# Gated pass of a graph network: two reorderings, one on ScalarE (turned attributes and batch sums) and one on TensorE (fold and next sums)

## The diff under test

TensorE runs `fold_halves` of a batch behind `sum_up` of the next batch's first step, where it ran ahead of it. ScalarE runs `place_eaT` of the step ahead of `keep_sums` and `copy_self`, where it ran behind them.

```diff
                             if 0 <= i - 5 < NQ:
                                 make_msg(i - 5)
+                            if 0 <= i - 6 < NQ:
+                                sum_up(i - 6)
                             if i > 7 and (i - 7) % PAIRS == PAIRS - 1:
                                 fold_halves((i - 7) // PAIRS)
-                            if 0 <= i - 6 < NQ:
-                                sum_up(i - 6)
...
                         for i in range(NQ + 7):
+                            if i < NQ:
+                                place_eaT(i)
                             if i > 7 and (i - 7) % PAIRS == PAIRS - 1:
                                 keep_sums((i - 7) // PAIRS)
                             if i - 1 in SELF_AT:
                                 copy_self(act, SELF_AT[i - 1])
-                            if i < NQ:
-                                place_eaT(i)
```

## What the kernel has to compute

```python
msg_in = jnp.concatenate([h[src], h[dst], e], axis=-1)          # e: 64 attributes of an edge
messages = jax.nn.silu(msg_in @ w1 + b1) @ w2 + b2
gates = jax.nn.sigmoid(msg_in @ wg + bg)
messages = messages * gates
agg = jax.ops.segment_sum(messages, dst, num_segments=n)
deg = jax.ops.segment_sum(jnp.ones((dst.shape[0],), h.dtype), dst, num_segments=n)
agg = agg / jnp.maximum(deg, 1.0)[:, None]
h_new = jax.nn.silu(jnp.concatenate([h, agg], axis=-1) @ wu + bu)
```

## The kernel as it stood

| | value |
|---|---|
| median of the runs | 2082.38 us |
| profiled execution, own time / span | 2084.78 us / 2082.9 us |
| TensorE matmuls, share of the span busy | 86% |
| TensorE weight loads | 67% |
| VectorE | 68% |
| ScalarE | 44% |
| GpSimd | 46% |

### Its profile

The page is one execution under the profiler, slowest core; times in us unless marked ns, Lnnn a source line. Parts: engine busy times, 40 slices in busy tenths (PEclk is TensorE's granted clock), DMA queues, the critical chain, the costliest instruction groups (busy, mean ns, idle before and its releaser), DMA issues. The chain is left out here.

```text
span 2082.9 us, 42888 instructions
## 1 busy us (share of the span) xinstructions
PE 1784.7 (86%) x13651; PEld 1386.1 (67%) x13651; DVE 1406.4 (68%) x4288; ACT 906.8 (44%) x2492; POOL 967.7 (46%) x998
## 2 busy tenths in 40 slices
PE   5799999999999737888575999995499999299996
PEld 4688888888888614444464788775468887266664
DVE  5677777777777487888657766646676765644566
ACT  2566666666666364565311544432044443411100
POOL 3766666666666020000056777736477776300000
PEclk9899999999999967999866999996599999699998
DMA  6977777777777101222182211115421111344542
GB/s 191 269 217 220 222 238 227 224 235 234 242 227 228 40 4 54 107 107 106 60 199 63 65 42 42 43 29 161 92 65 43 42 43 42 115 164 159 201 169 85
DMA packets 145066, 276.85 MB, mean 133 GB/s; under 512 B 28295, under 2 KB 88333, under 8 KB 141556
## 3 DMA queue, kind: packets, MB, share of 16 engines
q1 hardware_dynamic: 104526, 191.58, 28.2%
q0 software_dynamic: 35456, 79.88, 13.8%
q10 hardware_dynamic: 4854, 2.55, 0.5%
HBM read 228.82 MB, written 45.08 MB: 132 GB/s over the span
## 5 line engine op out<-in xcount | busy, mean ns | idle before, releaser
L1004 POOL DMA_INDIRECT gated_rows<-p_tab,src_idx x416 | 417.0, 1002 | 230.0 <-DVE gated_pre L1202 144.1
L1396 POOL DMA_INDIRECT ring<-table,src_idx x384 | 382.4, 996 | 149.0 <-issue 92.6
L2110 PE MATMUL bank<-counts,mean_xs 128*128 128x416 bf16 (+2 forms) x1350 | 219.1, 321 | 31.8 <-DVE mean_xs L1716 31.8
L1202 DVE TENSOR_TENSOR gated_pre<-bank,gated_rows 128x512 f32<-128x512 f32 x208 | 143.1, 688 | 147.7 <-PE bank L1045 147.1
L1045 PE MATMUL bank<-gated_wide_q,gated_comb 128*128 128x256 f32 x832 | 217.0, 384 | 0.0
L1527 ACT COPY attention_counts<-bank 128x475 f32 (+1 forms) x224 | 127.2, 568 | 176.5 <-PE bank L1551 153.7
L2110 PEld LDWEIGHTS bank<-counts,mean_xs 128*128 128x128 bf16 x1350 | 126.0, 97 | 115.7 <-issue 33.8
L1562 PEld LDWEIGHTS bank<-attention_counts,h_sb 128*128 128x128 f32 x900 | 158.1, 191 | 62.8 <-ACT attention_counts L1527 3.8
L1119 ACT ACTIVATE gated_sig<-gated_pre 128x512 f32<-128x512 f32 x208 | 131.2, 631 | 156.4 <-DVE gated_pre L1202 155.6
L1562 PE MATMUL bank<-attention_counts,h_sb 128*128 128x232 f32 (+1 forms) x900 | 192.4, 341 | 2.2 <-DVE attention_counts L1619 1.7
L1551 PE MATMUL bank<-attention_wide_b,scratch 128*128 128x400 f32 x448 | 190.3, 507 | 0.0
(11 more groups left out here) (413 smaller groups left out, 3927.6 us busy)
## 6 DMA issues: line engine op xcount, KB each, us to landing
counts<-count_tabs SPq DMA_DIRECT2D x16, 2675.0 KB, 9.6
h_sb<-in_edge_attr_dram SPq DMA_DIRECT2D x51, 512.0 KB
count_tabs<-mean_counts SPq DMA_DIRECT2D x8, 2675.0 KB, 8.0
gated_relr<-rel_rows SPq DMA_DIRECT2D x104, 128.0 KB, 5.0
gated_ids<-id_rows SPq DMA_DIRECT2D x26, 512.0 KB
gated_wide_q<-q_tab SPq DMA_DIRECT2D x208, 64.0 KB
attend_hot_lo<-low_hots SPq DMA_DIRECT2D x52, 256.0 KB, 2.9
gated_ea<-in_edge_attr_dram SPq DMA_DIRECT2D x51, 256.0 KB
```

Of the source, the lines that this page charges most:

```text
L1004: pool.indirect_dma_start(out=rows[:, q % TICKS, c, :], out_offset=None, in_=p_tab, in_offset=bass.IndirectOffsetOnAxis(ap=src_idx[:, b, j ...
L1202: dve.tensor_tensor(flat(pre[:, q % 2, :, :]), PRE[q % 2][:, :], flat(rows[:, q % TICKS, :, :]), ALU.add).then_inc(pre_ready, 1)
L1396: pool.indirect_dma_start(out=rows[:, n % RING, j, :], out_offset=None, in_=table, in_offset=bass.IndirectOffsetOnAxis(ap=src_idx[:, gathe ...
L2110: mm = pe.matmul(BANKS_D[q % ND][:, 0:width], xs[l][:, m // 3, m % 3, :], counts[:, s % 2, m // 3, at:at + width], start=(m == 0), stop=(m ...
```

## Forecast, written ahead of the run

The prediction took TensorE's order to bound the gated pass. It summed 2082.4 us + 0 (ScalarE) + about 1 (loads) = 2083 us, no change, range 2076 to 2091 us.

## Measured

Run time went up by 1.0%.

The kernel after takes 2105.42 us (median; 2101.96 to 2106.32) against 2083.86 us before (2079.66 to 2085.07). The ratio is 1.0103, 95% interval 1.009 to 1.0116: slower by about 21.6 us, 1%, where no change was forecast. The profiled execution took 2103.34 us, with a span of 2101.4 us.

A forecast was written before the change was run, and what follows sets the result against it.

The forecast's parts named there:

- TensorE's order bounds the pass, not a wait: Gated pass, 300 to 450 us: TensorE recorded busy 150.00 of 150 us, so its order sets the pace.
- ScalarE's half is worth 0 us: Even step: with the attributes' copies ahead of the sums' copy, both still fit; worth 0 us to the end.
- The 0.17 us without a load behind the sums: TensorE's gap after the sums' loads, 0.17 us, moves from before the turn to before the fold, once a batch.
- which load hides behind which matmul: TensorE: fold's load laid open, turn's 0.14 us partly hidden; 0 to 0.05 us a batch, 0 to 5 us.
- The way to slower: Fold's load open by 0.1 us a batch, nothing back: 10 us, 2093 us; chance of slower 0.18.

The follow-up runs named there:

- run 128: Not a run label: "run" is a verb before weight widths, of the kernel before with only its two fold matmuls swapped; 2102.07 us against 2081.36 us.

## Looking back

### Why the prediction was wrong

The main cause: in the new order TensorE goes from a wide weight tile (128 columns) into a narrow one (64 or 1) twice in every batch instead of once, because the fold's wide matmul now stands between the 64-column sums and its own one-column degree matmul, which stood side by side before. That costs about 0.2 us in each of 104 batches, 21.8 us by the starts of the weight loads, and the kernel became 21.6 us slower.

By the starts of the matmuls the 0.2 us are two steps of about 0.1 us, one at each entry; before, the only entry stood behind the fold. The first is behind the message's matmuls: the wide fold started 0.45 us behind them, the narrow sums start 0.54 us behind them. The second is behind the fold: the degrees started 0.26 us behind it and now 0.37 us. In the traces of this pass a wide load behind a wide matmul starts about 0.1 us ahead of its own matmul, while a narrow load, and a wide one behind a narrow matmul, starts together with it. So the fold's load, at 402.18 us for a matmul at 402.29 us before, is now laid open (both at 400.71 us). The open load alone did not make the second step: with an open load and a wide successor the interval behind the fold was 0.27 or 0.28 us, with a load ahead and a narrow successor 0.26 us, and only with both 0.37 us.

On this the Trainium skill says, on its page TensorEngine Tiling (Array Packing), under Key Properties: "Changing tiling mode (not just tile) drains the TensorE". The rows fit it where a narrow matmul follows a wide one, at about 0.1 us each here; the profile does not record a tiling mode or a drain. Whether the step from 1 column to 64 is a change of its own no run here tells, since 0.20 us behind the one-column degrees stood ahead of wide and narrow matmuls alike. Nor does any run part the width of a weight tile from the number of rows of the bank that its matmul writes (128, 64 or 1), as the two go together.

Point by point:

- *TensorE's order bounds the pass, not a wait.* Right. TensorE waited for no other engine between 150 and 600 us, and was recorded busy for 150.00 of 150 us before and after, at granted clock 1.00, with 1185 matmuls before and 1150 after.
- *ScalarE's half is worth 0 us.* Right. With that half alone the kernel took 2081.52 us against 2081.36 us; with TensorE's half alone it took 2102.19 us. The sums' copy ended at 399.53 us, well ahead of the fold's load at 400.71 us.
- *The 0.17 us without a load behind the sums passes from the turn to the fold, once a batch either way.* Right: 23.6 us of it before and 12.3 + 10.6 us after, in the same 450 us.
- *What changes is only which load hides behind which matmul, 0 to 0.05 us a batch, as the turn's load hides behind the short degree fold in exchange for the fold's.* This is the step that failed. The load of the turn (TensorE's transposes of the next attributes, right behind this group) gave nothing back: behind the degrees it starts with its matmul (401.28 us both), as it did behind the sums (403.12 us both). The fold's load was laid open by 0.11 us. And the longer way from the message's matmuls into a narrow tile, 0.54 us against 0.45 us, was not in the sum at all, since widths were not looked at. It has no idle row of its own, but the kernel before showed it in the loads of every second step, which has no fold, so that the sums follow the message: 404.96 to 405.60, 0.64 us, against 0.44 us to the fold in the other steps.
- *The way to slower: the fold's load laid open by 0.1 us a batch with nothing in return, 2093 us.* The load was laid open and nothing came back, as this way had it, but that is at most half of the loss: the interval behind the fold grew by 0.11 us, and only with a narrow matmul next. The other half, behind the message, was missing. Nor is the place behind the sums what lays the load open: with the kernel before left in its order and only the two fold matmuls swapped, so that the widths run 128, 1, 128, 64, the fold's load starts with its matmul as well, and the time was 2102.07 us against 2081.36 us.

Two runs took the second narrow entry out of the new order. With the degree matmul first in the fold, so that it stands beside the sums, the kernel took 2089.86 us; with the order kept and the degree matmul made 128 columns wide, 2090.86 us. Each gave back more than half of the loss: the interval behind the fold fell from 0.37 us to 0.28 and 0.27 us. Some 8 to 10 us stay in both, since the message is still followed by a narrow tile (0.54 us). The turn gives 0.05 us of it back: behind a wide matmul its load is 0.11 us ahead, and its second matmul group comes after 0.12 us instead of 0.17 us. In sum the matmul starts give 0.06 and 0.07 us a batch, 6 and 7 us; where the rest of the measured 8.5 and 9.7 us lies stays open.

### What to carry to other kernels

When TensorE is full, count how often its program goes from wide weights to narrow ones, and keep narrow matmuls side by side, one-column ones too; in this kernel a reordering that put a wide one between them cost 0.2 us a batch, although no wait appeared. Read such a cost from the starts of the loads and of the matmuls, group by group, and compare the same group ahead of different successors: busy shares and waits did not show it here. Loads alone can put it in the wrong place, because a load may start ahead of its matmul. An engine with slack that gets its work done earlier gave nothing here.

### What the runs showed that had not been expected

A matmul with a single column of weights is not cheap company here: its load is recorded at 0.080 us against 0.19 us for 128 columns, yet between wide ones it cost more than a wide one that does the same sum: the new order took 2105.42 us with it, 21.6 us more than the kernel before, and with the wide one 2090.86 us, 9.7 us more. From the fold's matmul to the turn's it was 0.37 + 0.20 us with one column and 0.27 + 0.22 us with 128. And swapping two neighbouring, independent matmuls of the kernel before, with nothing else touched, made it slower by 20.7 us, 1%.
